# The place of the out product and of VectorE's sums in the tile loop

**Trace summary.** How to read it: one execution, slowest core, us unless ns; L and a number is a source line. 1 busy time by engine, 2 the same in 40 slices (tenths; PEclk the granted TensorE clock), 3 DMA queues, 4 the chain that set the end, 5 groups by cost and what they waited for, 6 DMA issues and landing times.

```text
span 576.8 us, 10131 instructions; the slowest of 8 cores (571.9 to 576.8 us)
## 1 busy us (share of the span) xinstructions
PE 539.4 (94%) x3320; PEld 262.9 (46%) x3320; DVE 518.1 (90%) x1038; ACT 491.8 (85%) x431; POOL 466.5 (81%) x699
## 2 busy tenths in 40 slices
PE   0778999999999999999999999999999999999992
PEld 0765654444444444444444444444444444444441
DVE  4997999999899999999999999999999999999766
ACT  0597998799899999999999999999999999999873
POOL 3587989988778888888888888888888888888844
PEclk9997999999999999999999999999999999999997
DMA  8999778579867787777777877777887777775523
GB/s 232 336 336 343 249 157 210 148 181 242 211 194 203 212 219 206 198 189 205 191 190 211 218 200 207 207 202 209 220 215 187 190 205 198 186 207 147 130 91 145
DMA packets 141252, 118.63 MB, mean 206 GB/s; under 512 B 130320, under 2 KB 130320, under 8 KB 130960
## 3 DMA queue, kind: packets, MB, share of 16 engines
q1 hardware_dynamic: 141200, 117.99, 74.2%
HBM read 51.91 MB, written 33.55 MB: 148 GB/s over the span
## 4 chain that ended last, share of the span: by engine, by line
PE 80%; POOL 7%; DVE 4%; DMA 3%; issue 3%; ACT 2%; SPq 1%; POOLq 0%; ACTq 0%; DVEq 0%
PE py L443 70%; PE pu L459 3%; DMA ixT<-zix 2%; POOL k L1252 2%; PE px L499 2%; PE px L387 2%; PE pt L472 1%; DMA kq<-L_ffn_kernelT 1%; PE px L483 1%; POOL junk L1252 1%; DVE px L776 1%; POOL zix L1290 1%; PE pt L492 1%; PE pu L480 1%; SPq L312 1%
## 5 line engine op out<-in xcount | busy, mean ns | idle before, releaser
L443 PE MATMUL py<-kq,ixT 128*128 128x512 bf16 x2048 | 464.3, 380 | 2.3 <-DMA ixT<-zix 2.3
L443 PEld LDWEIGHTS py<-kq,ixT 128*128 128x128 bf16 x2048 | 197.6, 99 | 223.7 <-issue 11.0
L1325 POOL TENSOR_TENSOR x<-x,g 128x512 f32<-128x512 f32 x124 | 153.8, 1270 | 9.6 <-DVE g L807 7.2
L1053 ACT ACTIVATE xc<-x,st 128x2048 f32<-128x2048 f32 x32 | 64.1, 2004 | 39.4 <-DVE px L776 37.8
L1085 ACT ACTIVATE py<-brow,st 128x512 f32<-128x512 f32 x128 | 86.8, 678 | 4.1 <-DVE st L738 4.1
L738 DVE CUSTOM_DVE_ANT_0 t<-py,sc_bc,st 128x512 f32<-128x512 f32 x96 | 71.3, 742 | 12.9 <-PE py L443 12.8
L705 DVE BATCH_NORM_STATS2 t<-x 128x6 f32<-128x512 f32 x128 | 81.5, 680 | 0.0
L807 DVE TENSOR_TENSOR g<-px,g 128x1024 f32<-128x1024 f32 x62 | 73.1, 1219 | 6.1 <-PE px L499 2.6
L776 DVE SCALAR_TENSOR_TENSOR px<-px,ln,xc 128x1024 f32<-128x1024 f32 x64 | 77.6, 1257 | 0.1
L719 DVE TENSOR_REDUCE st<-xc 128x1 f32<-128x2048 f32 x32 | 72.8, 2276 | 0.0
L1308 POOL TENSOR_SCALAR zix<-zix 128x2048 bf16<-128x2048 f16 x31 | 58.8, 1897 | 17.2 <-ACT zix L1062 17.0
(11 more groups left out here) (159 smaller groups left out, 542.0 us busy)
## 6 DMA issues: line engine op xcount, KB each, us to landing
x<-L_attn_x SPq DMA_DIRECT2D x32, 1024.0 KB, 7.2
out<-x SPq DMA_DIRECT2D x31, 1024.0 KB, 4.7
kq<-L_ffn_kernelT SPq DMA_DIRECT2D x7, 1024.0 KB, 17.5
x<-L_ffn_kernelT SPq DMA_DIRECT2D x3, 1024.0 KB, 22.7
g<-L_ffn_kernelT SPq DMA_DIRECT2D x2, 1024.0 KB, 18.5
spare<-L_ffn_kernelT SPq DMA_DIRECT2D x2, 1024.0 KB, 20.4
xc<-L_ffn_kernelT SPq DMA_DIRECT2D x1, 1024.0 KB, 24.3
t<-L_ffn_kernelT SPq DMA_DIRECT2D x1, 1024.0 KB, 20.8
```

Source lines behind the costliest of these rows:

```text
L443: y = pe.matmul(bank[:], ixT[c % 2][:, 128 * j:128 * (j + 1)], kq[:, 8192 * q + 512 * j:8192 * q + 512 * (j + 1)], start=False, stop=(j == ...
L1053: s.activation(xc_t[c % 2][:], x_t[c % NX][:], AF.Identity, bias=st[:, 0:1], scale=-1.0)._wait_ge(dve_mean, c + 1).then_inc(act_xc, 1)
L1325: g.tensor_tensor(x_t[c % NX][:, quarter(q)], x_t[c % NX][:, quarter(q)], g_t[:, quarter(q)], OP.add)._wait_ge(dve_gated, 2 * c + 2).then_ ...
```

**Starting point.**

- median of 3 executions: 578.07 us (578.01 to 578.32)
- the profiled execution's own time: 578.62 us
- its span, slowest core (3): 576.8 us
- spans of the 8 cores: 571.9 to 576.8 us
- granted TensorE clock: 0.987 to 0.992
- busy: TensorE, VectorE, ScalarE, GpSimd: 94%, 90%, 85%, 81%
- chain that ended last: PE 80% (main matmuls alone 70%)

**Computes.**

```
xn = layernorm(x)
# recurrent branch, rank 8 scan and rank 32 hidden layer
n1 = layernorm(xn) * gamma + beta
u  = n1 @ W_in + b_in                       # [rows, 8]
h  = scan(decay, u)                         # along the sequence
y1 = xn + h @ W_out + b_out + n1 * D_skip
n2 = layernorm(y1) * gamma + beta
s  = y1 + relu(n2 @ W_down + b_down) @ W_up + b_up
# quantised branch, 2048 x 2048
y  = relu(fake_quant(xn) @ fake_quant(kernel) + fake_quant(bias))
out = x + s * silu(fake_quant(y))
```

**Modification.** In tiles 4 to 30 `out_term(i)` is issued behind the second half of the fourth quarter instead of ahead of it, and so just ahead of `low(i + 1)`. On VectorE `proj(i)` moves behind the fourth eviction. Tile 31 keeps the order between out product and halves. The wait of `stats` on `dve_mean` now stands for all tiles but the first.

```diff
@@ -667,8 +667,11 @@
                     half(i, 2, 0)
                     half(i, 2, 1)
                     half(i, 3, 0)
-                    out_term(i)
+                    if i == LAST:
+                        out_term(i)
                     half(i, 3, 1)
+                    if i < LAST:
+                        out_term(i)
                     if i + 1 < NCH:
                         low(i + 1)
                 turn_hidden(LAST)
@@ -699,7 +702,7 @@
                             dve_back, 1)
 
                 def stats(c, part):
-                    if part == 0 and 1 <= c < PRO + 3:
+                    if part == 0 and c:
                         v.wait_ge(dve_mean, c)
                     for q in (2 * part, 2 * part + 1):
                         b = v.bn_stats(t24[:, 6 * q:6 * q + 6], x_t[c % NX][:, quarter(q)])
@@ -994,11 +997,14 @@
                     scan_rows(i)
                     scaled(i)
                     evac(i, 2)
-                    proj(i)
                     if i + 3 < NCH:
                         stats(i + 3, 0)
                     scan_state(i)
+                    if i == LAST:
+                        proj(i)
                     evac(i, 3)
+                    if i < LAST:
+                        proj(i)
                 def last_numbers(q):
                     st, _ = cell(LAST)
                     v.tensor_scalar(q8[:, quarter(q)], t1[:, quarter(q)], st[:, 13:14], 0.0, OP.mult, OP.max)._wait_ge(
```

**Estimate beforehand.** TensorE, busy 94%, was taken as the bound: 1.4 us of wait less 0.5 us saved, less some overlap, gives 0.85 us per tile, 23 us over 27 tiles. Predicted 600 us, range 591 to 609 us.

**Effect.** Slower: a run takes 3.5% more time than it did.

The changed kernel took 599.62 us (median of 5), beside 578.32 us for the kernel before on the same chip: ratio 1.0346, 95% interval 1.0324 to 1.0368. That is 3.5% slower, or 21.3 us. One of the five executions (691.02 us) ran with a granted clock of 0.83 to 0.87 on one die, and two of the six of the last experiment's kernel (608.59 and 611.07 us) with 0.93 to 0.94; the ratios leave these out, while the medians given count them (without them 599.1 us here and 580.3 us there).

What follows compares the result with a forecast made beforehand.

Steps and rivals of the forecast that it cites:

- What bounds the kernel: TensorE, busy 94% of the span; the low product's wait for VectorE's sums costs nothing before the change.
- The cost of the wait: Low product begins about 1.3 us after the last half's end, behind eviction and sums; entered as 1.4 us per tile.
- What leaves the place between the halves: Out product and its gaps leave TensorE's fourth quarter: 0.5 us saved per tile, 0.34 us plus 0.15 us idle.
- The sum: Net loss per loop tile about 0.9 us, less some overlap: 0.85 us, for 27 tiles 23 us.
- The second limit: Later square, gate steps and gated products, to the fourth eviction's end: a round of about 16.0 us, under TensorE's 16.4 us.
- The other side: Sums come sooner, low product hides nearly all its wait, 0.5 us between halves kept: 574 us; chance of faster 0.03.

Runs made afterwards that it cites:

- the last experiment's kernel: Changed kernel with the low product behind the next tile's first half and ScalarE's square over columns 0 to 1023 only: 580.89 us, ratio 1.0045.

**Why the prediction was right.**

**Main cause, shown.** VectorE's sums, put behind the fourth eviction, come too late for the next tile's low product, which must not overwrite PSUM bank `pu` before they are read. With the full change the kernel took 599.6 us in place of 578.3 us; the low product starts 1.11 us after the out product and waits 0.70 us in each of the 27 changed tiles. With the sums alone put back ahead of the eviction that wait fell to 0.16 us and the time from 599.6 to 586.5 us. With the sums alone late (the out product back between the halves) it was 610.5 us, the slowest of all.

The late out product is no gain either, taken alone: with it late and the sums in their old place the kernel took 586.5 us, 8.1 us over before. The full change loses 21.3 us, less than the 32.1 us and 8.1 us of its two halves together, since the out product then runs inside a wait that is there anyway.

**What bounds the kernel: held.** The prediction took TensorE as the bound, with a dependency that was hidden until then. Before, the sums started at 315.63 and the low product at 317.49, 1.86 us apart. Of this the low product needs 0.33 us after the start of the sums, so 1.53 us were free. With the sums alone late they start 2.95 us behind the gate product in place of 0.22 us, 2.73 us later; 2.73 - 1.53 = 1.20 us is what the tile lost (1.19 us).

**The cost of the wait: mechanism right, size somewhat large.** The prediction put the low product's delay behind eviction and sums at 1.4 us per tile; the kernel with only the sums late shows 1.19 us (tile of 16.71 us, before 15.52 us). It allowed about 1.3 us from the last half's end to the low product, and its sum then took 1.4 us without a reason for the 0.1 us. In the trace after, 1.11 us pass from the out product's start: 0.10 us to the eviction, 0.68 us from there to the sums, 0.33 us to the low product. The prediction added the durations of eviction and accumulator (0.75 + 0.08 us), but they overlap: in the kernel before, too, the accumulator's read starts 0.68 us after the eviction.

**What leaves the place between the halves: held.** The estimate for taking the out product and its gaps from between the two halves was 0.5 us; with the sums late, moving it behind the half gave 0.44 us. That holds only while the low product waits anyway: with the sums early the same move cost 0.32 us. The out product's four px matmuls take 0.40 us together, while one of them takes 0.38 us: they run side by side, beside the gate product as well. So the whole out product takes about 0.4 us and not the 0.6 us of the prediction, which did not enter its sum. The Trainium skill ("TensorE: Matmul & The Clock Gate", Part 3) says that matmuls on different 32-row groups run at once, each adding some 4 ns to the time of one; this trace agrees, with four in 0.40 us.

**The sum: a little high.** Predicted 0.85 us for each of 27 tiles, 23 us; measured 1.19 - 0.44 = 0.75 us, 20.3 us by the tiles and 21.3 us by the medians. An undisturbed core shows 20.2 us. That the predicted 600 us and the measured 599.6 us are this near is partly luck: the loss per tile was 0.1 us too large, 2.7 us in all, the sum of 578.1 and 23 us is 601 us and not the 600 us written, and about 1 us came from the first tiles, which the prediction did not have. On the profiled core that was a longer DMA wait and 16 main matmuls at a clock that fell to half for a short time (5.21 us in place of 3.62 us).

**The second limit: seen, but by the wrong road.** The prediction feared a second limit, a round of about 16.0 us closed by VectorE, from the gated products to the end of the fourth eviction, just under TensorE's new tile. The runs show the second limit at 15.84 us, and it goes over ScalarE: out product, square, 11.76 us of ScalarE without a gap to the bias of the fourth quarter, the 16 matmuls of that quarter, out product. It doesn't bind in the full change: with ScalarE's square taken over half of its columns the changed kernel took 598.8 us, against 599.6 us. It does as soon as the sums' wait is short: with the sums back ahead of the eviction the tile is 15.84 us by the same ring, by the trace. Tiles of 15.84 us with the out product late are shorter than 16.0 us, so the round over VectorE is not as long as was counted. With the wait gone the ring over ScalarE was tested: with the low product moved behind the next tile's first half the kernel still took 589.0 us, and with the square over half of its columns as well it took 580.9 us. It exists because the out product moved: before, the square started right behind ScalarE's bias, with no idle time, and after it begins with 0.91 us of waiting for the out product. ScalarE's lines, before:

```profile
316.02 0.67 ACT L1085 ACTIVATE py<-brow,st 128x512 f32<-128x512 f32 x1
316.63 1.85 ACT L1106 ACTIVATE junk<-px 128x2048 bf16<-128x2048 f32 x1
```

and after:

```profile
324.84 0.67 ACT L1091 ACTIVATE py<-brow,st 128x512 f32<-128x512 f32 x1
326.43 1.88 ACT L1112 ACTIVATE junk<-px 128x2048 bf16<-128x2048 f32 x1 [0.91 <-PE px L483]
```

**The other side: did not occur.** It had the low product hide nearly all of its wait and the 0.5 us between the halves kept, for 574 us; 27 times 0.5 us would give 564.6 us, so some cost was left in it that the prediction doesn't name. With the sums early and the wait down to 0.16 us the kernel took 586.5 us, and with no wait left for the low product 589.0 us, in both with a tile of 15.84 us by that ring. So what this side counted on, as near as the runs come to it, did not make the kernel faster than before.

**What to carry to other kernels.**

Before moving work later on the bounding engine, look for what waits for its result, and for what the consumer stands behind on its own engine: here a 0.2 us sum behind a 0.8 us eviction cost 1.19 us per tile. A wait that shows no time in the profile still has a distance, here 1.86 us of which 1.53 us were free; what the wait is for can come later only by so much. Two moves in one change don't simply add: the late out product gave back 0.44 us while the sums were late and cost 0.32 us while they were early, so each part has to be measured with and without the other. When a wait is removed and the time returns only in part, follow the engine that has no idle time between the late result and the next wait, and shorten one instruction of it to see if the ring binds.

**What the runs showed of the hardware.**

In the even part of the loop the granted clock was 1.00, the upper level of 2.4 GHz, with 0.70 us of idle TensorE in every tile, and with 1.05 us where the sums alone were late. There the waits cost their own length and nothing more.

It was not so where two waits fell into one tile. In the kernel after, on the profiled core, 0.71 us and then 1.53 us of waiting with 0.71 us of small matmuls between them were followed by a granted clock of 0.50 to 0.52 (the lower level, 1.2 GHz) from 147.0 to 150.4 us, and 16 main matmuls took 5.21 us in place of 3.62 us. Another core waited 0.71 us and 1.68 us in the same tile and kept 1.00. The mean over the span, 0.988, hides this.

The low product's first matmul started 0.33 to 0.35 us after the start of sums that take 0.19 us, in all the kernels where it waited for them: some 0.15 us from the end of one to the start of the other.
